# Normalised rows stored by the node network, and a relation layer that stores plainly

## What was changed

The node network keeps layer 1's input in normalised form: it takes the statistics of its result `x1` in the same loop, stores `h1` (normalised, through ReLU) instead of `x1`, and stores `x1` plus the two later biases twice, to the output and over `agg0`. GpSimd, after its records are stored, reads them back in the order of nodes, waits until as many groups are stored as a group of records needs, fetches each record's own row from `agg0` and stores it by record. The relation layer reads `h1` by peer and own rows in sequence, adds the sums on VectorE, and stores rows with a plain indirect DMA. Its loop is unrolled. The diff, cut to its core:

```diff
 # node_network, GpSimd, after the records are stored
+            C.take(pool, rec_c, ROWS, NG)      # reads the records back, splits own, peer, put, need
+            for q in range(NQ):
+                b = q % 2
+                if q >= 2:
+                    pool.wait_ge(own_out[b], 16 * (q // 2))
+                up_to = pool.value_load(C.need[TE - 1:TE, q * G + G - 1:q * G + G], min_val=1, max_val=NG)
+                pool.wait_ge(stored, up_to)
+                pool.sem_inc(taken, 1)
+                for j in range(G):
+                    pool.indirect_dma_start(own[:, b, j, :], None, agg0[:, :],
+                                            IOA(C.own[:, q * G + j:q * G + j + 1], 0), bounds_check=N - 1,
+                                            oob_is_err=False).then_inc(own_in[b], 16)
+                if q >= 1:
+                    keep_own(q - 1)
 # node_network, VectorE
                 if t.ahead(2).exists():
                     mix(t.ahead(2))
+                if t.ahead(-1).exists():
+                    norm1.scales(dve, t.ahead(-1).g, t.ahead(-1).slot(2))
                 dve.wait_ge(x_shifted, t.g + 1)
-                dve.wait_ge(x1_out[b], t.round(2) * 32)
+                dve.wait_ge(x1_read, t.g + 1)
                 for c in range(2):
                     dve.wait_ge(o_mm, t.g * 2 + c + 1)
                     dve.tensor_tensor(x1[:, b, 2 * c:2 * c + 2, :], x[:, t.r, 2 * c:2 * c + 2, :], p_o[c][:, :, :],
                                       ALU.add).then_inc(x1_ready, 1)
+                dve.wait_ge(x1_ready, t.g * 2 + 4)
+                norm1.statistics(dve, t.g, b, x1[:, b, :, :])
+                dve.wait_ge(o_out[b], t.round(2) * 16)
...
+                dve.tensor_tensor(o[:, b, :, :], x1[:, b, :, :], late[:, 0, :].unsqueeze(1).to_broadcast([P, G, D]),
+                                  ALU.add).then_inc(o_ready, 1)
 # node_network, ScalarE
                     norm.root(act, t.ahead(2).g, t.slot(2))
+                if t.ahead(-1).exists():
+                    norm1.root(act, t.ahead(-1).g, t.ahead(-1).slot(2))
                 hidden(t, 0)
...
                 if t.ahead(1).exists():
                     second_half(t.ahead(1))
+                if t.ahead(-1).exists():
+                    new_rows(t.ahead(-1))
+            def new_rows(t):
+                b = t.slot(2)
+                act.wait_ge(h1_out[b], t.round(2) * 16)
+                ins = norm1.rows_out(act, t.g, b, h1[:, b, :, :], x1[:, b, :, :])
+                ins.then_inc(h1_ready, 1)
+                act.wait_ge(o_ready, t.g + 1)
+                act.wait_ge(h1_ready, t.g + 1)
+                act.sem_inc(x1_read, 1)
 # node_network, SyncE, for each group
-                sp.dma_start(in_dram(x1_dram, t), on_chip(x1, b, t)).then_inc(x1_out[b], 16)
-                sp.dma_start(in_dram(out, t), on_chip(x1, b, t)).then_inc(x1_out[b], 16)
+                sp.wait_ge(o_ready, t.g + 1)
+                sp.dma_start(in_dram(out, t), on_chip(o, b, t)).then_inc(o_out[b], 16)
+                sp.dma_start(in_dram(agg0, t), on_chip(o, b, t)).then_inc(a_out[b], 16)
+                if t.ahead(-1).exists():
+                    store_rows(t.ahead(-1))    # h1 to DRAM, then counts the group as stored
 # relation_layer: loop unrolled; no subtraction, statistics or roots
-                    pool.indirect_dma_start(out[:, :], IOA(put_idx[:, t.slot(4), j:j + 1], 0),
-                                            rows[:, t.slot(2), j, :], None, bounds_check=N - 1, oob_is_err=False,
-                                            compute_op=ALU.add).then_inc(put[t.slot(4)], 16)
+                    pool.indirect_dma_start(out[:, :], IOA(C.put[:, i:i + 1], 0), rows[:, b, j, :], None,
+                                            bounds_check=N - 1, oob_is_err=False).then_inc(put[b], 16)
-                    act.copy(rows[:, b, 2 * c:2 * c + 2, :], p_o[c][:, :, :]).then_inc(rows_ready, 1)
+                    dve.tensor_tensor(rows[:, b, 2 * c:2 * c + 2, :], own[:, b, 2 * c:2 * c + 2, :], p_o[c][:, :, :],
+                                      ALU.add).then_inc(rows_ready, 1)
```

More of the change, by code:

```diff
@@ L31 @@
 RC = 8
-C_PEER, C_PUT, C_W, C_SAME = 0, 1, 2, 3
+C_PEER, C_PUT, C_W, C_SAME, C_OWN = 0, 1, 2, 3, 4
 class Step:
@@ L48, in exists @@
     def exists(self):
-        return not isinstance(self.g, int) or self.g < self.n
+        return not isinstance(self.g, int) or 0 <= self.g < self.n
     def slot(self, ring):
@@ L335, in places @@
         dve.tensor_copy(rc(CS + C_PEER), node[:, 0, :])
+        dve.tensor_copy(rc(CD + C_OWN), node[:, 0, :])
+        dve.tensor_copy(rc(CS + C_OWN), node[:, 1, :])
         dve.tensor_copy(rc(CD + C_W), pick[:, 0, :])
@@ L425, in scales @@
         dve.tensor_scalar(self.gain[:, :], self.gain[:, :], 1.0, None, ALU.add).then_inc(self.late_ready, 1)
[L426 to L429, removed]
+        dve.tensor_tensor(self.late[:, 0, :], self.late[:, 0, :], self.late[:, 1, :], ALU.add) \
+           .then_inc(self.late_ready, 1)
         for k in range(self.AHEAD):
@@ L945, in broadcast_row, with __init__, sb, take @@
     return vector.rearrange("(a d) -> a d", a=1).to_broadcast([rows, vector.shape[0]])
-def node_network(nc, K, A, F, R, agg0, x1_dram, out):
+class Sorted:
+    def __init__(self, nc, ctx, rows):
+        def sb(name, shape, dt):
+            return ctx.enter_context(nc.sbuf_tensor(f"so_{name}", shape, dt))
+        self.NT = rows // TE
+        self.rec = sb("rec", [TE, self.NT, RC], F32)
+        self.own = sb("own", [TE, self.NT], I32)
+        self.peer = sb("peer", [TE, self.NT], I32)
+        self.put = sb("put", [TE, self.NT], I32)
+        self.need = sb("need", [TE, self.NT], I32)
+        self.rec_in = nc.alloc_semaphore("so_rec_in")
+        self.split = nc.alloc_semaphore("so_split")
+    def take(self, pool, rec_c, rows, most):
+        part = self.NT // 4
+        for k in range(4):
+            pool.dma_start(self.rec[:, k * part:(k + 1) * part, :], rows_of(rec_c, k, part, TE)) \
+                .then_inc(self.rec_in, 16)
+        pool.wait_ge(self.rec_in, 64)
+        pool.tensor_copy(self.own[:, :], self.rec[:, :, C_OWN])
+        pool.tensor_copy(self.peer[:, :], self.rec[:, :, C_PEER])
+        pool.tensor_copy(self.put[:, :], self.rec[:, :, C_PUT])
+        pool.tensor_scalar(self.need[:, :], self.rec[:, :, C_OWN], 1.0 / rows, 1.0, ALU.mult, ALU.add) \
+            .then_inc(self.split, 1)
+        pool.wait_ge(self.split, 1)
+        pool.tensor_scalar(self.need[:, :], self.need[:, :], float(most), None, ALU.min).then_inc(self.split, 1)
+        pool.wait_ge(self.split, 2)
+def node_network(nc, K, A, F, R, C, agg0, rec_c, h1_dram, own_dram, out):
     N = A["x"].shape[0]
@@ L969, in node_network @@
         x1 = sb("nn_x1", [P, 2, G, D])
+        h1 = sb("nn_h1", [P, 2, G, D])
+        o = sb("nn_o", [P, 2, G, D])
+        own = sb("nn_own", [TE, 2, G, D])
         h_t = sb("nn_h_t", [P, 2, DC, ROWS])
@@ L974, in node_network @@
         p_o = [pb(f"nn_p_o{c}", [P, 2, D]) for c in range(2)]
-        norm, x_in, h_ready = F.norm, F.x_in, F.h_ready
+        norm, x_in, h_ready, late = F.norm, F.x_in, F.h_ready, F.late
+        norm1 = Norm(nc, ctx, "n1", lambda what: sem(f"x1_{what}"), P, G, K["eps"])
         agg_in = [sem(f"agg_in{r}") for r in range(XB)]
-        x1_out = [sem(f"x1_out{b}") for b in range(2)]
+        o_out = [sem(f"o_out{b}") for b in range(2)]
+        h1_out = [sem(f"h1_out{b}") for b in range(2)]
+        own_in = [sem(f"own_in{b}") for b in range(2)]
+        a_out = [sem(f"a_out{b}") for b in range(2)]
+        own_out = [sem(f"own_out{b}") for b in range(2)]
+        x1_read = sem("x1_read")
+        o_ready = sem("o_ready")
+        h1_ready = sem("h1_ready")
+        stored = sem("stored")
+        taken = sem("taken")
         x_shifted = sem("x_shifted")
@@ L1001, in on_chip, with loops @@
             return buf[0:REST, slot, 0, :] if is_last(t) else buf[:, slot, :, :]
-        def groups(eng, body):
-            over_groups(eng, NG, UN, UN, body)
-        start = [Step(0, k, UN, NG) for k in range(XB)]
+        def loops(eng, lo, hi, body):
+            with eng.Fori(lo // UN, hi // UN) as i:
+                for r in range(UN):
+                    body(Step(i, r, UN, NG))
+        start = [Step(0, k, UN, NG) for k in range(UN)]
+        last = [Step(NG // UN - 1, k, UN, NG) for k in range(UN)]
+        def groups(eng, body):
+            for t in start:
+                body(t)
+            loops(eng, UN, NG - UN, body)
+            for t in last:
+                body(t)
         @block.sync
@@ L1019, in _, with store_rows @@
             for b in range(2):
-                sp.sem_inc(x1_out[b], 32)
+                sp.sem_inc(o_out[b], 16)
+                sp.sem_inc(h1_out[b], 16)
+            def store_rows(t):
+                b = t.slot(2)
+                sp.wait_ge(h1_ready, t.g + 1)
```

(245 more changed lines are left out.)

## What the kernel has to compute

```python
h = jnp.maximum(_layernorm(x, axis=-1), 0.0)
x = x + L0(h, ...)   # messages per edge, segment sums, then a two-layer node network on all nodes
h = jnp.maximum(_layernorm(x, axis=-1), 0.0)
x = x + L1(h, ...)   # for each edge, both ways: w[rel] * (h[peer] @ weight), summed by node, + bias
...                  # L2 and L3: attention layers, only rows that have edges get more than a bias
```

## Baseline

| | |
|---|---|
| median of 3 runs | 1861.4 us |
| profiled execution | 1860.04 us, span 1858.1 us |
| busy: PE, DVE, ACT, POOL | 72%, 49%, 29%, 56% |
| 850 to 900 us (node network): PE, DVE, ACT, POOL busy of 50 us; granted PE clock | 50.00, 22.75, 17.03, 0.00; 1.00 |
| 1050 to 1100 us (relation layer): the same | 27.61, 23.82, 12.66, 42.08; 0.76 |
| first and last start of the relation layer's indirect stores | 983.5 us, 1269.3 us |

### One profiled run, no edit

The page is one execution under the profiler, slowest core; times in us unless marked ns, Lnnn a source line. Parts: engine busy times, 40 slices in busy tenths (PEclk is TensorE's granted clock), DMA queues, the critical chain, the costliest instruction groups (busy, mean ns, idle before and its releaser), DMA issues. The chain is left out here.

```text
span 1858.1 us, 19442 instructions
## 1 busy us (share of the span) xinstructions
PE 1333.4 (72%) x5198; PEld 965.2 (52%) x5198; DVE 910.5 (49%) x2548; ACT 530.6 (29%) x1095; POOL 1038.8 (56%) x790
## 2 busy tenths in 40 slices
PE   3749995799989999999936555550798935426652
PEld 1527773466656666666625444440565625425542
DVE  3427774344454444444335444442566677624663
ACT  1213332233323333333212222220444410026300
POOL 3046654787247556500048888887665207866287
PEclk8779998899989999999967777775677766557655
DMA  9953332355434444444133444433222003432044
GB/s 324 280 137 67 68 52 30 119 146 148 143 113 141 138 142 148 144 152 143 69 78 57 61 60 61 60 54 59 61 53 58 23 0 36 47 59 67 12 47 46
DMA packets 168509, 172.12 MB, mean 93 GB/s; under 512 B 111525, under 2 KB 137172, under 8 KB 166212
## 3 DMA queue, kind: packets, MB, share of 16 engines
q0 software_dynamic: 120832, 54.07, 19.0%
q1 hardware_dynamic: 39585, 110.45, 18.7%
q10 hardware_dynamic: 8051, 7.14, 1.3%
HBM read 86.68 MB, written 88.01 MB: 94 GB/s over the span
## 5 line engine op out<-in xcount | busy, mean ns | idle before, releaser
L1181 PE MATMUL nn_p_o<-nn_w,nn_hid 128*128 128x256 f32 x1248 | 281.7, 384 | 9.6 <-ACT nn_hid L1114 9.6
L1163 PE MATMUL nn_p_h<-nn_h_t,nn_w 128*128 128x512 f32 (+1 forms) x640 | 278.1, 588 | 0.9 <-DVE nn_h_t L1075 0.9
L1181 PEld LDWEIGHTS nn_p_o<-nn_w,nn_hid 128*128 128x128 f32 x1248 | 235.4, 191 | 48.5 <-issue 16.7
L2042 POOL DMA_INDIRECT out_x<-a_rows,a_idx x80 | 173.3, 2166 | 77.2 <-issue 76.3
L1163 PEld LDWEIGHTS nn_p_h<-nn_h_t,nn_w 128*128 128x128 f32 x640 | 121.2, 191 | 135.0 <-issue 132.7
L1282 POOL DMA_INDIRECT out_x<-rl_rows,rl_put_idx x80 | 158.9, 1987 | 28.1 <-issue 26.0
L1535 POOL DMA_INDIRECT as_x<-out_x,as_idx x80 | 113.3, 1416 | 63.1 <-issue 34.9
L613 POOL DMA_INDIRECT agg<-em_rows,em_put_idx x40 | 83.9, 2097 | 80.8 <-issue 73.0
L118 POOL DMA_DIRECT2D token<-ident x16 | 8.7, 554 | 213.4 <-POOLq L84 150.8
L373 POOL DMA_INDIRECT rec_by_node<-rc_c_out,rc_c_idx x80 | 95.7, 1196 | 56.1 <-POOL rc_c_idx L367 38.7
L1090 DVE TENSOR_TENSOR nn_x<-nn_x,nn_p_o 128x512 f32<-128x512 f32 x80 | 54.9, 688 | 145.6 <-PE nn_p_o L1181 141.4
(11 more groups left out here) (253 smaller groups left out, 2590.2 us busy)
## 6 DMA issues: line engine op xcount, KB each, us to landing
agg<-nn_x SPq DMA_DIRECT2D x25, 800.0 KB, 40.1
nn_x<-in_x SPq DMA_DIRECT2D x39, 512.0 KB, 5.2
nn_agg<-agg SPq DMA_DIRECT2D x39, 512.0 KB, 6.8
x_by_node<-nn_x SPq DMA_DIRECT2D x39, 512.0 KB, 3.0
out_x<-nn_x SPq DMA_DIRECT2D x39, 512.0 KB, 7.4
em_ef_t<-in_edge_attr_t ACTq DMA_DIRECT2D x10, 500.0 KB, 5.2
dst_row<-in_dst SPq DMA_DIRECT2D x1, 2500.0 KB
em_src_row<-in_src SPq DMA_DIRECT2D x1, 2500.0 KB
```

What stands on the lines that cost most here:

```text
L1163: mm = pe.matmul(p_h[k][:, 0:n], w1[:, c, k * P:(k + 1) * P], h_t[:, b, c, 0:n], start=(c == 0), stop=(c == DC - 1))
L1181: mm = pe.matmul(p_o[c][:, jj, :], hid[:, b, k, j * P:(j + 1) * P], w2[:, k, :], start=(k == 0), stop=(k == HC - 1))
L2042: pool.indirect_dma_start(out[:, :], IOA(idx[:, b, j:j + 1], 0), rows[:, b, j, :], None, bounds_check=N - 1, oob_is_err=False, compute_op= ...
```

## Expected

The prediction took the node network's ring, with no slack behind PE, as the bound: 1861 + 125 (ring) + 15 (tail) - 68 (relation layer) = 1933 us, and a little for the clock, gave 1938 us, range 1890 to 1985.

## Timing with the edit

The edit cost 11.0% of the run time.

The changed kernel took 2064.2 us (median of 4 runs, 2060.9 to 2073.1) against 1861.0 us before: 1.110 times as long, 95% interval 1.108 to 1.112. The spans of the two traces differ by 203.1 us.

| start, us | before | after |
|---|---|---|
| last addition of x1 in the node network | 938.0 | 1073.9 |
| first load of the relation layer | 942.3 | 1213.4 |
| last store of the relation layer | 1269.3 | 1476.2 |
| end of the span | 1858.1 | 2061.2 |

A forecast was written before the change was run, and what follows sets the result against it.

The forecast's parts named there:

- a ring that had no slack: Node network, x1's addition through ScalarE's root to output matmuls: about 14.8 us, same as PE; new work there costs +125 us.
- 3.2 us a group for 39 groups: Node network: statistics 1.95 us, late biases 1.22, second root 0.3; 3.5 us less some 0.3 hidden; +125 us in all.
- a little: Node network: a lower clock in a PE that now pauses, added to the sum of 1933 us for 1938.
- the fetch of own rows: GpSimd: 80 x 1.75 = 140 us, lying under the node network except for its last group.
- a tail of 15 us: After the node network: the last group's fetch of own rows stays exposed, some +15 us.
- 68 us shorter: Relation layer: about 63 us from the stores and some 5 more at the start.
- cheaper stores: Relation layer, GpSimd: 80 accumulating stores of 1.99 us become plain indirect stores of 1.20, giving back about 63 us.
- an earlier start: Start of the relation layer: no index has to be made, some 5 us saved.

## Afterwards

### Why the direction was right and the size far too small

**The node network was forecast 125 us longer, by work put into a ring that had no slack. It was 135.9 us longer, for that reason.** In each group of nodes VectorE's addition of x1, its statistics for the next rows, ScalarE's root, the hidden blocks and TensorE's output matmuls follow on each other. Before, this ring took 14.8 us, as long as PE's own work. The change put the statistics of x1 and the addition of the later biases behind the addition of x1, ahead of the statistics that ScalarE's root waits for; the forecast was 3.2 us a group for 39 groups. The stretch from the addition to the output matmuls took 10.55 us instead of 7.60, all of it on VectorE, and PE's idle time ahead of those matmuls rose from 9.6 to 115.3 us. With only the order changed, so that the new work stood behind the statistics that the root waits for, the last addition of x1 came at 937.9 us (938.0 before, 1073.9 with the change). The work itself costs the node network nothing there; its place did.

**The clock was called "a little", for which the forecast added 5 us; it was some 26 us of the 135.9.** With a pause of 2.8 us in every group, the output matmuls took 8.86 us instead of 7.17 in 9 of the 22 groups from 600 to 1000 us, and their busy time over the kernel rose from 281.7 to 307.4 us. The granted clock over one of the 8.86 us was 0.81, with 0.50 (the level of 1.2 GHz) for some 2 us of it; over one of the 7.17 us it was 1.00 (2.4 GHz). From 700 to 750 us it was 0.97, against 1.00 before; with the order changed it was 1.00 again. The Trainium skill, in "TensorE: Matmul & The Clock Gate", section "What's actually happening", says that PE is throttled by default and that activity releases it; the rows agree in that 1.00 stood with a PE busy throughout and 0.97 with the pauses. So the forecast's 3.2 us a group was in fact about 2.8 of pause and 0.7 of clock (1.69 us in 9 of 22 groups).

**The step that failed: "the fetch of own rows, 80 x 1.75 = 140 us, lies under the node network except for its last group", with a tail of 15 us.** GpSimd fetches the own rows of the records in 20 groups and stores each group to memory, and the relation layer can't start before the last is stored. The gap between the node network's last addition and the relation layer grew by 135.2 us, from 4.3 to 139.5, where the forecast had 15, and this one term is most of the miss. The forecast counted only GpSimd's time to issue. But the rows pass through two slots: a group may be fetched only when the store of the group two before has landed, and that store was issued only after the last fetch, so its landing (a median of 8.2 us from 1100 to 1200 us, when the node network had ended, and 7.6 to 13.1 in all) stands in the way of nearly every group: 172.5 us of waiting in 17 groups. The fetch took 327 us from its first issue to its last (869.7 to 1197.1) and not 140. With four slots and nothing else changed it kept up with the node network, the gap fell to 29.9 us, and the kernel took 1957.0 us instead of 2064.2. So 109.6 us of the 135.2 went with the slots, and the 25.6 that stayed are near the forecast's tail. The fetch also started late: GpSimd was held from 820.1 to 865.9 us by reading its own records back, for which the forecast had nothing.

The Trainium skill, in "DMA: Bandwidth & Descriptors", section "Anatomy of one DMA — SWDGE (gpsimd) path", says that the fixed part of such a transfer is mostly the wait for its completion, and fits one from GpSimd at 2.0 us plus bytes over 436 GB/s. An estimate from that fit of the Trainium skill for a group's 512,000 bytes is 3.2 us. The measured landing is 7.6 us at least, so the measurement decides.

**The relation layer was forecast 68 us shorter, 63 by cheaper stores and 5 by an earlier start; it was 64.2, and that close only by luck.** From its first store to its last it was 71.5 us shorter (285.8 to 214.3). Most of this is the plain indirect store, 1210 ns instead of 1987 with the accumulation: 80 x 0.777 = 62 us, at a price read from a plain store elsewhere in the kernel before (1196 ns). But from its first load to its first store it was 7.3 us longer (41.2 to 48.5). The first fetch did come 5.5 us earlier behind the first load, but then VectorE waited for `rec_dst`, a load that ScalarE had issued (before, then after the change):

```profile
957.84 0.19 DVE L1348 CAST rl_flag_d<-rec_dst 125x40 bf16<-125x40 f32 x1 [7.69 <-DMA rec_dst<-rec_by_dst]
1252.25 0.19 DVE L1424 CAST rl_flag_d<-rec_dst 125x40 bf16<-125x40 f32 x1 [17.40 <-DMA rec_dst<-rec_by_dst]
```

From the issue of that load to this cast it took 38.5 us instead of 14.5. An earlier load was not tried.

**Main cause.** The changed kernel is 203 us slower because of two waits that the change made: VectorE's new work stood ahead of the statistics that ScalarE's root waits for (+135.9 us, some 26 of them by the clock), and the relation layer had to wait for own rows whose stores' landing was exposed by two slots (+135.2 us, 109.6 of them by the slots). The shorter relation layer gave back 64.2. With both waits removed and all work kept, the kernel took 1855.6 us: 208.5 us less than the changed kernel, and 0.2% less than before the change. There the gain of the relation layer is spent again on the own rows: their fetch starts only at 828.6 us and takes 161, so the layer starts 62 us later than before the change (1004.6 against 942.3) and is 64 us shorter.

### What to carry to other kernels

When work is added to an engine that looks half idle, follow the ring it enters, from this instruction to the engine that waits for the next one and back, and put the new work behind the instruction that others wait for. For a copy through slots (fetch, then store), count the landing and not only the issuing: with two slots and each store issued one round late, the wait for the landing was paid in 17 of 20 rounds here, and two more slots removed it.

### What was not expected of the hardware

The records, of 32 bytes each, were slow to read back: four transfers of 80 KB each took GpSimd from 820.1 to 865.9 us, with 3.0 us of issuing for each. With the order changed it was as long, 776.2 to 824.5 us. Whether the small rows are the reason was not tried. The rows of that stretch, from the changed kernel's timeline:

```profile
820.14 6.10 POOL L969 DMA_DIRECT2D so_rec<-rec_by_node  x2 [4.19 <-DMA rec_by_node<-rc_c_out,rc_c_idx]
843.29 5.97 POOL L969 DMA_DIRECT2D so_rec<-rec_by_node  x2 [17.05 <-issue]
865.89 0.32 POOL L972 CAST so_own<-so_rec 125x80 int32<-125x80 f32 x1 [16.64 <-DMA so_rec<-rec_by_node]
```

A store of 500 KB from GpSimd's queue landed in a median of 9.3 us, those of 512 KB from SyncE's queue in medians of 3.2 to 5.0 us in the same kernel. Whether the queue or the fetches issued just ahead of it make the difference was not tried.

In the node network pauses of 2.8 us per group came with a lower granted clock in some groups (0.81 over the output matmuls from 709.65 us) and not in others (1.00 over those from 729.06); the groups between kept the old 7.17 us.
